# Attention steps of a transformer block with all five engines' orders rewritten and two batches interleaved in finer pieces

## What was changed

All five orders within an attention step are new. TensorE no longer handles one batch after the other: the turning of the maxima of batch 2t-1 comes in the middle of the step after the third group of values of batch 2t-2, both halves of the maxima's scores come earlier, and the fourth group of values of either batch comes some places later. VectorE, ScalarE, GpSimd and SyncE follow. The low part of the fourth group (u = 3) of the first batch is subtracted within its step. Each group of values now has its own count for the exponentials to wait for (`pv_used`), two waits of TensorE for bank 6 and bank 7 are stated anew (`free_6`, `free_7`), and the 14 fillers of a step become 12: six pairs, all in the first half of the step, each behind a wait for an exponential. The orders before stand in the listing above; of them the diff shows only what is new.

```diff
--- before.py
+++ after.py
@@ -353,38 +353,37 @@
             def step(t, p):
...
+                if has(t, 1, E):
+                    load_w(t, 1)
...
+                if has(t, 0, G - 1):
+                    load_ctx(t + 1)
...
+                if batch_in(t, 1, 2):
+                    put_xn2(2 * t - 3, 1)
...
+                if batch_in(t, 0, 0):
+                    put_x1(2 * t - 2, 0)
...
+                if batch_in(t, 1, 2):
+                    put_x1(2 * t - 3, 1)
...
@@ -463,30 +462,25 @@
...
             def step(t, p):
...
+                if batch_in(t, 0, 0):
+                    exp_lo(2 * t - 2, 0)
+                if has(t, 0, G):
+                    x_plus_bo(t, p)
+                if batch_in(t, 1, 2):
+                    rstd_2(2 * t - 3)
+                if has(t, 0, G):
+                    piece_lo(t, 0)
+                if batch_in(t, 1, 0):
+                    exp_lo(2 * t - 1, 0)
+                if has(t, 0, G):
+                    piece_lo(t, 1)
+                if has(t, 0, G - 1):
+                    rstd_1(t + 1)
+                if batch_in(t, 0, 0):
+                    rstd_2(2 * t - 2)
+                if has(t, 0, G):
+                    piece_lo(t, 2)
+                    piece_lo(t, 3)
...
@@ -576,14 +570,20 @@
...
             def exps(b, u):
...
-                if u in (0, 3):
-                    wait(act, ("pv_used", "po_ps")[u // 3], b)
+                if u == 3:
+                    wait(act, "po_ps", b)
+                else:
+                    wait(act, "pv_used", 3 * (b - 1) + u + 1)
                 wait(act, pl_ready[(u + 2) % 4], b + u // 2)
...
                     .then_inc(s["exp_done"], 1)
...
+            def maxima_T(b):
+                act.wait_ge(s["mT_ps"], b + 1)
+                copy(mT[:, :], pM[:, :]).then_inc(s["mT_ready"], 1)
             def oT_out(b):
...
                 copy(oT[:, :, :], pT6).then_inc(s["o_ready"], 1)
@@ -593,61 +593,53 @@
                 copy(xn2T[:, :, :], pT6).then_inc(s["x2T_ready"], 1)
...
             def step(t, p):
...
+                if batch_in(t, 0, 0):
+                    maxima_T(2 * t - 2)
+                if has(t, 0, G):
+                    x_out(t)
+                if known(t) and t == 0:
+                    ctx_out(t)
+                if batch_in(t, 0, 0):
+                    exps(2 * t - 2, 0)
+                    exps(2 * t - 2, 1)
+                if has(t, 0, G):
+                    qk_hi(t, 0, pA, "q")
+                if known(t) and t == 0:
+                    qk_hi(t, 2, pB, "k")
+                if batch_in(t, 1, 2):
+                    oT_out(2 * t - 3)
+                if batch_in(t, 0, 0):
+                    exps(2 * t - 2, 2)
+                    exps(2 * t - 2, 3)
+                if has(t, 0, G):
+                    piece_hi(t, 0)
+                if batch_in(t, 0, 2):
+                    xn2_T(2 * t - 4)
+                if batch_in(t, 1, 0):
+                    maxima_T(2 * t - 1)
+                if has(t, 0, G):
+                    piece_hi(t, 1)
+                if batch_in(t, 1, 0):
+                    exps(2 * t - 1, 0)
+                    exps(2 * t - 1, 1)
+                if has(t, 0, G):
+                    v_hi(t, p)
+                if batch_in(t, 0, 0):
+                    oT_out(2 * t - 2)
+                if has(t, 0, G - 1):
+                    ctx_out(t + 1)
+                if batch_in(t, 1, 0):
+                    exps(2 * t - 1, 2)
+                if has(t, 0, G):
+                    piece_hi(t, 2)
+                if batch_in(t, 1, 0):
+                    exps(2 * t - 1, 3)
+                if batch_in(t, 1, 2):
+                    xn2_T(2 * t - 3)
+                if has(t, 0, G - 1):
+                    qk_hi(t + 1, 2, pB, "k")
+                if has(t, 0, G):
+                    piece_hi(t, 3)
...
@@ -799,68 +791,64 @@
                     .then_inc(s["sc_ready"], 1)
...
             def step(t, p):
...
+                q = 1 - p
+                if batch_in(t, 1, 2):
+                    exp_lo(2 * t - 3, 3)
+                if batch_in(t, 0, 2):
+                    ln_2(2 * t - 4, 0)
+                if batch_in(t, 1, 0):
+                    maxima(2 * t - 1, 0)
+                    maxima(2 * t - 1, 1)
+                if batch_in(t, 1, 2):
+                    heads_out(2 * t - 3)
+                if has(t, 0, G):
+                    qk_lo(t, 0, pA, "q")
+                if known(t) and t == 0:
+                    qk_lo(t, 2, pB, "k")
+                if batch_in(t, 0, 0):
+                    exp_lo(2 * t - 2, 1)
+                if batch_in(t, 1, 0):
+                    maxima(2 * t - 1, 3)
+                if batch_in(t, 1, 2):
+                    residual(2 * t - 3, 1, p)
+                if batch_in(t, 1, 0):
+                    maxima(2 * t - 1, 2)
+                if batch_in(t, 0, 0):
+                    exp_lo(2 * t - 2, 2)
+                if batch_in(t, 1, 0):
+                    maxima_out(2 * t - 1)
+                if batch_in(t, 1, 2):
+                    ln_2(2 * t - 3, 1)
+                if batch_in(t, 0, 0):
+                    exp_lo(2 * t - 2, 3)
+                if batch_in(t, 0, 2):
+                    score(2 * t - 4)
+                if batch_in(t, 0, -2):
+                    maxima(2 * t, 1)
+                    maxima(2 * t, 0)
+                if batch_in(t, 0, 0):
+                    heads_out(2 * t - 2)
+                if has(t, 0, G - 1):
+                    ln_1_stats(t + 1)
+                if batch_in(t, 0, -2):
+                    maxima(2 * t, 3)
+                    maxima(2 * t, 2)
+                if batch_in(t, 1, 0):
+                    exp_lo(2 * t - 1, 1)
+                if batch_in(t, 0, -2):
+                    maxima_out(2 * t)
+                if batch_in(t, 0, 0):
+                    residual(2 * t - 2, 0, q)
+                if has(t, 0, G - 1):
+                    ln_1(t + 1)
+                if batch_in(t, 1, 0):
+                    exp_lo(2 * t - 1, 2)
+                if has(t, 0, G):
+                    v_lo(t, p)
+                if batch_in(t, 1, 2):
+                    score(2 * t - 3)
+                if has(t, 0, G - 1):
+                    qk_lo(t + 1, 2, pB, "k")
...
@@ -1085,20 +1073,33 @@
...
             def values(b, bb, p, u):
...
-                if u == 0:
-                    wait(pe, "on_ready", b)
                 pe.wait_ge(pl_ready[u], b + 1)
                 for k in range(4 * u, 4 * u + 4):
...
                         ins = pe.matmul(pO[:, h, :], w[:, k, :], V[:, r, p, bb, h, :],
...
-                if u >= 2:
-                    ins.then_inc(s[("pv_used", "po_ps")[u - 2]], 1)
+                ins.then_inc(s["po_ps" if u == 3 else "pv_used"], 1)
+            def turn_maxima(b):
+                pe.wait_ge(s["mm_ready"], b + 1)
+                pe.transpose(pM[:, :], mm[:, :], identh[:, :]).then_inc(s["mT_ps"], 1)
+            def free_6(t, last, heads, outs, turned, routed):
+                done = {"o_ready": heads, "x1_ready": outs, "x2T_ready": turned, "sc_ready": routed}
+                if known(t) and t >= G:
+                    for name, n in done.items():
+                        wait(pe, name, min(2 * t + n, B))
+                else:
+                    wait(pe, last, 2 * t + done[last])
+            def free_7(t, last, n):
+                wait(pe, last, min(n, B) if known(t) else n)
...
             def turn_heads(b):
...
-                wait(pe, "sc_ready", b - 1)
...
@@ -1113,7 +1114,6 @@
             def turn_xn2(b, bb):
...
-                wait(pe, "x1_ready", b + 2 if not known(b) else min(b + 2, B))
...
                 ins.then_inc(s["x2T_ps"], 1)
@@ -1133,98 +1133,106 @@
...
                     pe.matmul(ps[:, :], identh[:, :], trih[:, :].unsqueeze(1).to_broadcast([P, 4, P]), start=True, stop=True)
...
-            def stay_warm(t, b, n):
...
-                    if n == 1:
-                        pe.wait_ge(s["exp_done"], 4 * b + 3)
...
+            def stay_warm(t, exps, n):
+                pe.wait_ge(s["exp_done"], exps)
+                fill(psST[0], n)
...
             def step(t, p):
...
+                if batch_in(t, 0, 0):
+                    turn_maxima(2 * t - 2)
+                if has(t, 0, G):
+                    turn_x(t)
+                if known(t) and t == 0:
+                    turn_ctx(t)
+                if batch_in(t, 1, 0):
+                    scores(2 * t - 1, 1, q, 0, False)
+                if batch_in(t, 0, 0):
+                    pe.wait_ge(s["mT_ready"], 2 * t - 1)
+                    scores(2 * t - 2, 0, q, 0, True)
+                if has(t, 0, G):
+                    project_q(t)
+                if known(t) and t == 0:
+                    project_k(t)
+                if batch_in(t, 1, 2):
+                    free_7(t, "mT_ready", 2 * t - 1)
+                    values(2 * t - 3, 1, p, 3)
+                if has(t, 1, G):
```

(188 more changed lines are left out.)

## What the kernel has to compute

```python
def _L0_xcond_ref(query, key, value, tau, delta, Wq, bq, Wk, bk, Wv, bv, Wo, bo):
    q = _split_heads(query @ Wq.T + bq)
    k = _split_heads(key @ Wk.T + bk)
    v = _split_heads(value @ Wv.T + bv)
    scores = jnp.einsum('bhqd,bhkd->bhqk', q, k)
    scores = scores * tau[:, :, None, None] + delta[:, None, None, :]
    scores = scores / jnp.sqrt(jnp.asarray(DK, scores.dtype))
    p_attn = jax.nn.softmax(scores, axis=-1)
    x = jnp.einsum('bhqk,bhkd->bhqd', p_attn, v)
    ...
    return x @ Wo.T + bo
...
x = x + _L0_xcond_ref(_layernorm(x, axis=-1), ctx_1024, ctx_1024, condB_tau[:, None], fside_BxS2_0, ...)
x = x + _L0_ffn_ref(_layernorm(x, axis=-1), W1, b1, W2, b2, Wr, br)
```

## The kernel as it stood

| | |
|---|---|
| time, median of 3 | 593.28 us (592.89 to 597.51) |
| profiled execution, its own time | 596.89 us |
| span of the profiled execution | 595.2 us |
| TensorE busy with matmuls | 473.1 us (79%) |
| VectorE busy | 324.6 us (55%) |
| GpSimd busy | 260.8 us (44%) |
| ScalarE busy | 242.3 us (41%) |
| mean granted clock of TensorE | 0.881 |

### Profiler output for the unedited kernel

How to read it: one execution, slowest core, us unless ns; L and a number is a source line. 1 busy time by engine, 2 the same in 40 slices (tenths; PEclk the granted TensorE clock), 3 DMA queues, 4 the chain that set the end, 5 groups by cost and what they waited for, 6 DMA issues and landing times.

```text
span 595.2 us, 13763 instructions
## 1 busy us (share of the span) xinstructions
PE 473.1 (79%) x4527; PEld 379.1 (64%) x4528; DVE 324.6 (55%) x629; ACT 242.3 (41%) x510; POOL 260.8 (44%) x269
## 2 busy tenths in 40 slices
PE   3447778777777777877249999999999999999960
PEld 2324556555555555555125888888888988889850
DVE  6125558677776858584651655454464464564520
ACT  2224636373646455473002453353452442443510
POOL 6223426354545454441405144554545545544332
PEclk9856869697989888896558999999999999999995
DMA  4546455563737372621202122322332332333122
GB/s 123 179 118 153 141 150 171 132 181 113 201 106 208 102 187 83 174 94 33 88 0 57 34 41 43 53 46 42 54 51 37 60 44 39 58 46 45 21 26 26
DMA packets 44491, 52.99 MB, mean 89 GB/s; under 512 B 4488, under 2 KB 40808, under 8 KB 44328
## 3 DMA queue, kind: packets, MB, share of 16 engines
q1 hardware_dynamic: 35624, 40.46, 23.7%
q0 software_dynamic: 8832, 12.06, 12.9%
HBM read 35.72 MB, written 16.79 MB: 88 GB/s over the span
## 4 chain that ended last, share of the span: by engine, by line
PE 66%; DVE 16%; DMA 7%; issue 4%; ACT 4%; SPq 1%; POOL 0%; DVEq 0%; ACTq 0%; POOLq 0%
PE bank L985 20%; PE bank L1278 19%; PE bank L1027 4%; DVE mm L759 3%; PE bank L1040 3%; DVE mx L751 2%; PE bank L1066 2%; ACT PT L584 2%; PE bank L1256 2%; PE bank L1110 2%; PE bank L1071 2%; DVE rs L709 1%; DMA QK<-q_dram 1%; PE bank L1237 1%; PE bank L1067 1%
## 5 line engine op out<-in xcount | busy, mean ns | idle before, releaser
L1278 PE MATMUL bank<-w2h,QK 128*128 x736 | 124.1, 273 | 0.0
L985 PE MATMUL bank<-xc,w1h 128*128 128x256 f16 x736 | 121.8, 273 | 0.4 <-DVE xc L956 0.4
L1278 PE MATMUL bank<-w2l,QK 128*128 x368 | 100.3, 273 | 0.0
L985 PE MATMUL bank<-xc,w1l 128*128 128x256 f16 x368 | 100.3, 273 | 0.0
L671 ACT ACTIVATE PT<-bank,bcols 128x256 f32<-128x256 f32 x184 | 73.4, 475 | 12.3 <-PE bank L985 12.0
L985 PEld LDWEIGHTS bank<-xc,w1h 128*128 x736 | 71.9, 98 | 8.7 <-issue 0.6
L1278 PEld LDWEIGHTS bank<-w2h,QK 128*128 128x128 f16 x736 | 72.0, 98 | 8.3
L966 DVE TENSOR_TENSOR QK<-PT,QK 128x512 f16<-128x512 f32 x92 | 63.7, 692 | 7.6
L766 DVE TENSOR_TENSOR PT<-PT 128x512 f16<-128x512 f32 x48 | 35.1, 732 | 44.3 <-ACT PT L584 44.3
L524 POOL DMA_INDIRECT out_dram<-x,wr x24 | 38.9, 1621 | 44.8 <-DMA out_dram<-x,wr 37.0
L583 ACT ACTIVATE PT<-bank 128x512 f32<-128x512 f32 x64 | 38.4, 599 | 43.8 <-PE bank L1071 43.8
(11 more groups left out here) (172 smaller groups left out, 832.6 us busy)
## 6 DMA issues: line engine op xcount, KB each, us to landing
stage<-in_L_ffn_W_dram SPq DMA_DIRECT2D x32, 512.0 KB, 5.2
k_dram<-qkc SPq DMA_DIRECT2D x24, 128.0 KB
QK<-k_dram SPq DMA_DIRECT2D x16, 192.0 KB
q_dram<-qkc SPq DMA_DIRECT2D x24, 128.0 KB
QK<-q_dram SPq DMA_DIRECT2D x16, 192.0 KB
xn_dram<-xn SPq DMA_DIRECT2D x17, 128.0 KB, 3.1
xin<-in_x_dram SPq DMA_DIRECT2D x8, 256.0 KB, 3.5
cin<-in_ctx_dram SPq DMA_DIRECT2D x8, 256.0 KB, 5.3
```

What stands on the lines that cost most here:

```text
L985: ins = pe.matmul(ps, lhs(a, k), rhs(b_, k), start=first and k == 0 and i == 0, stop=last and k == KT - 1 and i == 2)
L1278: ins = pe.matmul(ps, (hh, hl)[a][p][:, c, i * P:(i + 1) * P], (w2h, w2l)[b_][:, bass.ds(e2 * (FC * D) + c * D, D)], start=(c == 0 and a = ...
```

## Forecast, written ahead of the run

No engine is full, so the order sets the attention step. 2.5 + 0.9 + 0.2 - 1.2 = 2.4 us a step, over 7.7 steps and a part of the ends 19 us: 574 us, range 560 to 591.

## Measured

Change in run time: +1.2%.

The changed kernel takes 602.34 us (median of 4 runs, 600.11 to 603.01), the kernel before 594.06 us on the same occasions. The ratio is 1.0123 with a 95% interval of 1.0072 to 1.0174: slower by about 1.2%. The profiled execution of the changed kernel is its fastest run (600.11 us, span 598.4 us), and that of the kernel before (596.89 us, span 595.2 us) lies near the slow end of its runs, so the two traces differ by 3.2 us where the medians differ by 8.3. The other 5 us stand in no trace.

The account below looks back on a forecast made before the run.

Parts of the forecast that it names:

- The waits for the maxima and x1: TensorE's waits in the attention steps, 39.1 us or 5.1 us a step; half should go, 2.5 us a step.
- The clock: project_q's products run at the low clock level after the long wait; a shorter wait gives back 0.9 us a step.
- Two fillers fewer: TensorE's fillers in a step: two fewer give 0.6 us, of which 0.2 us a step was counted in the sum.
- New waits: VectorE carries more in the second half of a step; new waits there take back 1.2 us a step.
- A part of the ends: Gain at the ends of the attention, counted with 7.7 steps at 2.4 us each; together 19 us.
- The way to the other side: TensorE waits in the second half, its clock falls over k's projection; each step gains 1 us, about 601 us; slower: chance 0.12.

## Looking back

### Why the prediction was wrong

The prediction was 574 us, with 560 to 591 as range; 602.34 us were measured, slower where faster was forecast.

The main cause of the outcome is the trip of the new q through DRAM. The new order of TensorE asks for q 8.4 us after making it, and q is back 16.4 us after (in the step read above). TensorE waits 52.2 us for it in seven steps, where the kernel before waited 2.0. With the q of the step before in its place, so that nobody waits for the trip of the new one (20.1 us of waits for the loading of the old one were left), the changed kernel took 566.9 us and the kernel before 595.3. So without the trip the change is worth 28 us by the medians (32 by the ratios), and with it the change costs 8.

Step by step (the prediction read a step of 30.5 us off one pair of marks; the mean of six is 31.1, which moves no term by much):

- The waits for the maxima and x1 (39.1 us, of which half should go, 2.5 us a step): nearly all went, from 39.1 to 1.9 us, 37.2 / 7.7 = 4.8 us a step. The mechanism was right and the size was about twice the forecast. With the trip of q taken away these waits stayed at 1.7 us.
- The clock (0.9 us a step from project_q): its products went from 637 to 425 ns, 8 x 0.212 = 1.7 us a step. But the wait for q took part of it back. After 8 us of idling the granted clock was 0.55 for 4 us, and the second half of project_v took 2.05 us, not 1.03; its products rose from 415 to 524 ns on average, 8 x 0.109 = 0.9 us a step. What is left, 0.8 us, is near the forecast, but it is a larger gain less a loss that the forecast did not have.
- Two fillers fewer (0.2 us a step on the path): 84 fillers in seven steps against 98, as forecast. What they are worth in time no run shows.
- New waits (1.2 us a step, put on VectorE's second half): this is the step that failed. TensorE's waits for VectorE's heads and low parts did grow, from 7.1 to 13.3 us, 0.8 us a step. But the new wait that counts was 52.2 / 7 = 7.5 us a step, on a DMA. The prediction counted VectorE's work and left the transfers at nothing. The scores that need the new q had moved from 12.7 to 8.4 us behind project_q, and SyncE's order had put two more row blocks (x1) ahead of q's stores and the context right in front of them. SyncE's order is the smaller part: with it alone put back as before the changed kernel took 597.8 us. The order of both could be read in the diff, and the length of the trip in the trace of the kernel before. There, in its first step, the low part of q was done at 56.94 us and the stacks landed at 66.91 us, 10.0 us later, which is more than 8.4 us even with the order of transfers of the kernel before. Two lines of that chain:

```profile
56.24 0.70 DVE qkc L740
...
62.80 4.11 DMA QK<-q_dram
```

- "A part of the ends" as a gain: the last steps lost 9.2 us (69.0 against 59.8 us from the turning of x that opens the seventh full step to the routing). Up to the step of the last two batches it was 28.6 us against 25.3, with a wait for q of 6.3 us in it. That step, from its first turning of the maxima to its last values, took 24.7 us (256.61 to 281.35) against 19.2 (259.54 to 278.74). With the trip of q taken away the stretch from the seventh turning still took 65.8 us, against 61.8 in the kernel before with the same edit.

The way to the other side that the prediction named (TensorE waits for VectorE in the second half of a step, its clock falls over the projection of k, each step gains 1 us) gave 601 us, close to the time measured. That was luck, as the reason was another. TensorE's clock did not fall over the projection of k (381 ns a product, 405 before), the large wait was not for VectorE, and a step got shorter by 0.7 us. Moving 0.9 MB of transfers behind q's stores, with no engine's work touched, took 14.8 us off (to 587.6 us), which a bound by VectorE does not allow.

Two edits show that the trip's length and its cover are not the same lever. The shorter trip (the 0.9 MB moved) paid in full: 14.2 us less waiting, 14.8 us less time. More cover in TensorE's order alone, with the scores that need q behind the second half of project_v, paid nothing (605.2 us): VectorE's order still had the maxima of those scores ahead of the heads, and the wait moved there (TensorE's waits for the normalized heads from 10.6 to 24.1 us, for the low parts of the exponentials from 2.7 to 13.3).

What the last two batches lose was read from the trace and not tested by a run. VectorE's timeline of the changed kernel there:

```profile
256.58 2.35 DVE L758 TENSOR_TENSOR PT<-PT 128x512 f16<-128x512 f32 x1
258.85 2.21 DVE L785 TENSOR_SCALAR xn<-x,mv,rs 128x256 f32<-128x256 f32 x1
260.98 1.27 DVE L743 TENSOR_REDUCE mx<-bank 128x4 f32<-128x512 f32 x2
...
262.46 0.42 DVE L768 TENSOR_TENSOR on<-bank,rec 128x256 f32<-128x256 f32 x1
```

GpSimd's timeline there:

```profile
256.25 4.66 POOL L439 TENSOR_TENSOR w2l<-stage,w2h 128x1024 f16<-128x1024 f32 x2
```

TensorE's:

```profile
263.03 0.66 PE L1104 MATMUL bank<-ident,on 128*128 128x128 f32 x2 [3.48 <-DVE on L768]
```

The new order puts a low part, ln_2 and two maxima ahead of the heads. The first two are slow beside GpSimd's two weight pieces (2.35 and 2.21 us, where the low parts took 0.68 us as the median and the layernorm's step 0.40 us in the kernel before), and TensorE waits 3.5 us. After that it runs at the low clock level earlier than before: the output product took 2.08 us at 265.01 us, at a granted clock of 0.50, and 1.11 us at 264.22 us in the kernel before, at 1.00.

### What to carry to other kernels

Before an order is made finer, list every round trip through DRAM with its length from the trace and the work that covers it, and check the new order against that list, with the transfers that its queue will hold just ahead of it. A store that somebody waits for belongs ahead of bulk loads that nobody needs yet. To know what a suspected trip costs, let the reader take last step's data, in both kernels: the difference gives the price, and the control shows whether the probe itself costs anything (here 0.15%, within its interval).

### What the runs showed of the hardware

Transfers issued ahead of a store delay it, though they go elsewhere. From the first store of q to its stacks, which wait for it, it was 4.4 us where the last 512 KB and a row block had been issued about 4 to 6 us earlier (the kernel before), 7.5 us with 0.9 MB more within the last 4 us (the changed kernel) and 6.2 us with those 0.9 MB behind the stores. The Trainium skill, "DMA: Bandwidth & Descriptors", section "Queues, rings and completion order", says that on each DMA engine the descriptors of one queue are consumed in ring order, and the three numbers agree with it.

An operation of VectorE from SBUF to SBUF took about five times as long beside one of GpSimd. The second layernorm's last step (128x256 f32, SBUF to SBUF), mean ns over the stretch from 40 to 274 us, first the changed kernel:

```profile
L785 DVE TENSOR_SCALAR xn<-x,mv,rs 128x256 f32<-128x256 f32 x14 | 29.2, 2082 | 2.8 <-POOL rs L459 2.8
```

and the kernel before, where it did not meet GpSimd's weight pieces in the step read here:

```profile
L793 DVE TENSOR_SCALAR xn<-x,mv,rs 128x256 f32<-128x256 f32 x14 | 5.7, 404 | 0.0
```

In the changed kernel it starts at 147.14 us, 0.06 us after a weight piece of GpSimd, and both end within 0.2 us of each other (149.35 and 149.20). The Trainium skill, "SBUF — State Buffer", section "SBUF: two separate sides", says that VectorE and GpSimd share one pair of ports: whichever starts first, a GpSimd operation or a VectorE operation that is in a two-port mode or has two inputs in SBUF, holds the pair for its whole instruction while the other blocks. The trace agrees. The maxima, which VectorE reduces out of PSUM, took 682 ns on average in both kernels. The kernel before paid the same on other operations: the negated maxima (L759) took 1167 ns on average there, and 293 ns in the changed kernel (L751). So the new order moved this loss rather than removing it, and VectorE's busy time over the whole kernel hardly changed (324.6 and 320.8 us).
